# Vision tower on one core: where the token product stands between attention groups, and how many sigmoids empty four score banks

### What does this kernel compute?

```python
h = _L0_tok_ref(x, Wp, bp)             # einsum('bnd,ed->bne', patches, Wp) + bp; 196 tokens, 768 -> 192

# attention: 12 heads of 16
q, k, v = split_heads(x @ Wq.T + bq), split_heads(x @ Wk.T + bk), split_heads(x @ Wv.T + bv)
score = sigmoid(einsum('bhif,bhjf->bhij', q, k) / sqrt(192) + bias)
attn = einsum('bhij,bhjf->bihf', score, v)
o = attn.reshape(b, n, f) @ Wo.T + bo

h = layernorm(h + o)                   # then the slot experts (ffn) and a second layernorm
```

### What does the change do?

The first half of the token product moves from the end of a step to the next step, just ahead of the second half, behind the rest of attention. So both halves run as one group. The two sigmoids of a score group become one over four banks, and the counts that the waits compare with are halved.

```diff
@@ scores
-                    pe.wait_ge(sig_done, 12 * p.n + 6 * i + 2 * g)
+                    pe.wait_ge(sig_done, 6 * p.n + 3 * i + g)
@@ attend_main
-                pe.wait_ge(sig_done, 12 * p.n + 6 * i + 4)
+                pe.wait_ge(sig_done, 6 * p.n + 3 * i + 2)
@@ attend_rest
-                pe.wait_ge(sig_done, 12 * p.n + 12)
+                pe.wait_ge(sig_done, 6 * p.n + 6)
@@ step of TensorE
-            def step(p, first=False, next_too=True, second_too=True):
+            def step(p, first=False, next_too=True):
 
                 ahead = nxt(p)
                 scores(p, 0, 0)
                 if not first:
                     attend_rest(prv(p))
                 if next_too:
+                    tok_main(ahead, 0)
                     tok_main(ahead, 1)
                 scores(p, 0, 1)
...
                 scores(p, 1, 2)
                 attend_main(p, 1)
-                if second_too:
-                    tok_main(nxt(ahead), 0)
 
             pe.wait_ge(emb_in, 64)
             tok_main(at(0), 0)
...
             qk(at(0))
-            tok_main(at(1), 0)
             pe.wait_ge(const_in, CONSTS)
             step(at(0), first=True)
@@ sigmoid of ScalarE
-                for half in range(2):
-                    strips = slice(2 * half, 2 * half + 2)
-                    dst = sigM[:, strips, g] if g < 2 else sigL[i][:, :, half]
-                    fn(dst.rearrange("p a t n -> p a (t n)"), ps_sc[0:TP, strips, 0:TWO],
-                       ACT.Sigmoid, bias=abias, scale=float(D) ** -0.5).then_inc(sig_done, 1)
+                if g < 2:
+                    dst = sigM[:, :, g].rearrange("p (b c) t n -> p b c (t n)", b=2)
+                else:
+                    dst = sigL[i].rearrange("p c b t n -> p b c (t n)")
+                fn(dst, ps_sc[0:TP, :, 0:TWO].rearrange("p (b c) n -> p b c n", b=2), ACT.Sigmoid, bias=abias,
+                   scale=float(D) ** -0.5).then_inc(sig_done, 1)
```

More of the change, by code:

```diff
@@ L591, in _ @@
             step(at(IMG2 - 3))
-            step(at(IMG2 - 2), second_too=False)
-            step(at(IMG2 - 1), next_too=False, second_too=False)
+            step(at(IMG2 - 2))
+            step(at(IMG2 - 1), next_too=False)
             attend_rest(at(IMG2 - 1))
```

### What does the profiler show before the change?

How to read it: one execution, slowest core, us unless ns; L and a number is a source line. 1 busy time by engine, 2 the same in 40 slices (tenths; PEclk the granted TensorE clock), 3 DMA queues, 4 the chain that set the end, 5 groups by cost and what they waited for, 6 DMA issues and landing times.

```text
span 1304.2 us, 31460 instructions
## 1 busy us (share of the span) xinstructions
PE 1171.4 (90%) x11843; PEld 751.5 (58%) x11843; DVE 516.4 (40%) x1714; ACT 681.5 (52%) x1226; POOL 118.9 (9%) x265
## 2 busy tenths in 40 slices
PE   6999999999999999999999999589997888887552
PEld 3666666666666666666666666356663454444431
DVE  1133243233324323332432333478881111121897
ACT  2555555555555555555554555379992222222577
POOL 0000000000000000000000000022211000000420
PEclk9999999999999999999999999779999999999655
DMA  5121111112111111211211100021108999986453
GB/s 177 38 76 37 37 59 51 37 37 74 37 37 66 45 37 37 74 37 37 74 37 37 39 36 2 1 66 26 26 21 301 370 378 363 372 328 267 127 147 119
DMA packets 44816, 135.83 MB, mean 104 GB/s; under 512 B 5831, under 2 KB 32369, under 8 KB 32497
## 3 DMA queue, kind: packets, MB, share of 16 engines
q1 hardware_dynamic: 31792, 125.77, 26.2%
q10 hardware_dynamic: 12992, 9.64, 2.5%
HBM read 122.56 MB, written 12.83 MB: 104 GB/s over the span
## 4 chain that ended last, share of the span: by engine, by line
PE 72%; ACT 10%; DMA 10%; issue 3%; DVE 2%; ACTq 1%; SPq 1%; POOL 0%; DVEq 0%; POOLq 0%
PE psum L487 13%; PE psum L414 11%; DMA arena<-in_w 9%; PE psum L503 7%; PE psum L424 5%; PE psum L431 5%; ACT arena L939 4%; PE psum L435 4%; PE psum L468 4%; PE psum L518 4%; PE psum L541 3%; PE psum L715 3%; PE psum L546 3%; PE psum L473 2%; PE psum L696 2%
## 5 line engine op out<-in xcount | busy, mean ns | idle before, releaser
L770 ACT ACTIVATE arena<-psum,arena 98x784 f32<-98x784 f32 x384 | 329.8, 911 | 306.1 <-PE psum L487 306.1
L487 PE MATMUL psum<-arena 32*98 32x196 f32 x3072 | 177.8, 344 | 8.7 <-ACT arena L770 8.7
L1059 DVE TENSOR_TENSOR arena<-psum,arena 98x384 f32<-98x384 f32 x64 | 32.7, 553 | 335.2 <-PE psum L546 335.2
L487 PEld LDWEIGHTS psum<-arena 32*98 32x98 f32 x3072 | 115.1, 159 | 77.7 <-issue 76.4
L414 PE MATMUL psum<-arena 128*128 128x392 f32 x384 | 145.7, 515 | 10.0 <-DMA arena<-in_wv_lo 8.8
L414 PEld LDWEIGHTS psum<-arena 128*128 128x128 f32 x384 | 68.7, 192 | 66.6 <-issue 20.9
L503 PE MATMUL psum<-arena 98*32 98x196 f32 x2048 | 100.1, 335 | 0.0
L971 POOL COPY arena<-arena 98x768 f32 x32 | 26.4, 825 | 694.3 <-DVE arena L1059 694.3
L1044 DVE TENSOR_SCALAR arena<-psum,arena 64x392 f32<-64x392 f32 x64 | 43.3, 677 | 101.4 <-PE psum L435 100.9
L503 PEld LDWEIGHTS psum<-arena 98*32 98x32 f32 x2048 | 60.5, 110 | 32.5 <-issue 13.1
L740 PE MATMUL psum<-arena 64*98 64x192 f32 x256 | 46.7, 516 | 35.6 <-DVE arena L1258 28.1
(11 more groups left out here) (122 smaller groups left out, 1755.4 us busy)
## 6 DMA issues: line engine op xcount, KB each, us to landing
arena<-in_w SPq DMA_DIRECT2D x64, 1152.0 KB, 6.8
arena<-in_x SPq DMA_DIRECT2D x32, 1176.0 KB, 5.2
out<-arena ACTq DMA_DIRECT2D x32, 294.0 KB
arena<-logit_coefficients SPq DMA_DIRECT2D x64, 49.0 KB, 2.5
slot_outputs<-arena SPq DMA_DIRECT2D x32, 96.0 KB, 7.1
arena<-slot_outputs SPq DMA_DIRECT2D x64, 48.0 KB, 2.5
arena<-in_wp SPq DMA_DIRECT2D x1, 576.0 KB, 6.2
arena<-in_wqk SPq DMA_DIRECT2D x1, 192.0 KB, 5.7
```

The source lines that it names most:

```text
L487: last = mm(ps_sc[0:TP, c, t * NTOK:(t + 1) * NTOK], k_s[rows, cols(i, t)], qm[p.par][g][rows, i * NTOK:(i + 1) * NTOK], start=True, stop= ...
L770: fn(dst.rearrange("p a t n -> p a (t n)"), ps_sc[0:TP, strips, 0:TWO], ACT.Sigmoid, bias=abias, scale=float(D) ** -0.5).then_inc(sig_done, 1)
```

### How long did it take before?

| quantity | value |
|---|---|
| time, median of 3 | 1307.11 us (1305.96 to 1320.68) |
| profiled execution, its own time | 1305.98 us |
| its span | 1304.2 us |
| TensorE matmul busy in the span | 1171.4 us (90%) |
| ScalarE busy in the span | 681.5 us (52%) |
| VectorE busy in the span | 516.4 us (40%) |
| 200 to 300 us: TensorE / ScalarE / VectorE busy | 99.62 / 53.17 / 35.27 us |
| 200 to 300 us: granted TensorE clock | 1.00 |
| 800 to 860 us: TensorE busy, granted clock | 39.24 us, 0.77 |

### What was predicted before the run?

TensorE was taken to bound the attention stage. A 0.84 us stall per step, net 0.75 us at 30 borders, made 22.5 us less 0.15, giving 1329 us, range 1318 to 1338.

### What happened to the run time?

Slower: a run takes 2.2% more time than it did.

| quantity | before | changed |
|---|---|---|
| median beside each other | 1310.53 us (4 executions) | 1370.96 us (4: 1398.36, 1342.93, 1343.63, 1398.29) |
| ratio, first comparison | | 1.0222, 95% interval 1.0134 to 1.0311 |
| second comparison, median | 1310.73 us (7) | 1329.69 us (4: 1324.31 to 1337.61) |
| ratio, second comparison | | 1.0131, 95% interval 1.0096 to 1.0166 |

The kernel became slower. The ratios leave out executions more than 1.5% above the fastest of their kernel, such as the two of 1398 us, so they are smaller than the ratio of the two medians in the first comparison.

The account below looks back on a forecast made before the run.

Parts of the forecast that it names:

- a new wait in the attention stage: At each step border TensorE would want the score banks at 304.86 but get them at 305.70, a stall of 0.84 us.
- ScalarE can't start earlier: At the step's end ScalarE first writes out the next step's keys, so the last sigmoid cannot begin sooner.
- The sigmoid of four banks: In the attention stage, one sigmoid of twice the width should take 1559 ns, as 392 more elements cost 324 ns.
- The other distances between score groups inside a step: Elsewhere in a step the shorter sigmoid stays under TensorE's work; the closest other border keeps about 0.4 us of slack.
- 0.75 us at each of 30 borders: Net cost between attention steps, at 30 of 31 borders: 22.5 us, less 0.15 us at the last border.
- the delay from the sigmoid's end to the next scores: At the step border TensorE would resume 0.14 us after the sigmoid's end, as at the start (32.85 to 32.99).
- the merging: In the token product, one ending before scores goes, whose last matmul takes an estimated 0.09 us longer than the others.
- The other stages are untouched: Outside the attention stage, no time was added to the sum.
- A lowered clock: A lower granted TensorE clock after the stalls would push the kernel over 2% slower; slower had chance 0.27.

### Why was the prediction right about the new wait and wrong in its number?

The forecast was 1329 us, between 1318 and 1338; the first comparison measured a median of 1370.96 us. The forecast was one sum: a new wait in the attention stage, and nothing anywhere else.

**The main cause.** The change made the kernel slower because the half token product at the end of a step had covered ScalarE's last sigmoid. With it gone, TensorE waits at the border of two steps until the four score banks are emptied. In the traces the distance from the last scores of one step to the first of the next, less the half product, grew from 2.32 to 3.08 us; the first scores of all to the last took 799.4 us before and 815.4 and 816.2 us in two executions of the changed kernel, 16 to 17 us more. What the first comparison measured beyond that came from a longer low clock in the dispatch stage, which is told further down. Two runs and one reading of the traces tie the 16 to 17 us to this one place:

- With the wide sigmoid alone, and the half product back at the end of the step, the stage took 798.0 us.
- With the half product away but two of ScalarE's write-outs of keys (1.18 us together) moved behind that sigmoid, the stage took 802.4 us, and the kernel 1.0021 times the time of the kernel before (0.9963 to 1.0079), where the change alone had 1.0131 (1.0096 to 1.0166). The medians of all its executions and of the kernel before beside them, 1324.52 and 1318.59 us, are 5.9 us apart.
- The product itself didn't slow down: as one group it took 4.16 us, as two 4.36.

The half product moved with the two narrow sigmoids kept was not run, so what the wide sigmoid changes in the wait itself is known only from its length, 1.56 us where the pair took 1.71.

**What the prediction had right.** It said that TensorE bounds this stage, that the half product hid the sigmoid, that ScalarE can't start earlier for the keys ahead of it, and that a wait appears at each border. The sigmoid of four banks was put at 1559 ns from two narrower ones, and took 1569. The other distances between score groups inside a step kept their length, as said (4.11, 4.47, 3.15 and 4.54 us in both kernels).

**Terms that were too large.** The sum was 0.75 us at each of 30 borders, 22.5 us. The step really grew from 25.28 to 25.85 us, by 0.57. About half of the 0.18 us between them is the delay from the sigmoid's end to the next scores: I took 0.14 us from the first step, while inside the loop it was 0.05 (310.98 to 311.03); the wait itself came to 0.76 us (3.08 less 2.32) and not 0.84. The other half is the merging: I gave one group of twelve 0.09 us less than two of six, and it took 0.20 less. The second comparison's median of 1329.69 us lies beside the forecast of 1329 partly by luck: this term was 5 to 6 us too large, and the low clock in dispatch, which wasn't in the sum, can add as much or more.

**The step that failed.** "The other stages are untouched" was true of their instructions and false of their time. I took the 130.7 us that the dispatch stage had in one trace as a constant. A lowered clock stood in the prediction only as a sentence on how the time might pass 2%, as a result of the new waits, and with no time in the sum. In eight traces of six kernels the dispatch stage took 130.7, 143.5 (twice), 146.0 (twice), 146.1 (twice) and 203.5 us, as the granted TensorE clock stayed at 0.50, the 1.2 GHz level, for different lengths behind its start: about 13 us in the trace that I read, 44 to 51 in six others, and some 198 in one. In that last one TensorE was busy in 187.36 of the first 189.10 us and its 98x98 transposes took 372 ns in the median, 248 in the others. This gives the rest of the measured time: the changed kernel's two traced executions were 31.6 and 92.4 us longer than the trace of before, and of this 12.8 and 72.8 us lie in dispatch, 2.8 and 2.6 among the experts, and 15.7 and 16.7 in the attention stage.

**Is that clock a consequence of the change?** The runs don't show it. The unchanged kernel, traced again, had a dispatch stage of 146.0 us too, and 6 of its 40 executions took 1377 to 1385 us; with the wide sigmoid alone it was two of four (1377.70 and 1379.68). The unchanged kernel with 0.67 us more of matmuls in every step, and no new wait, had 146.1 us. So a dispatch stage of some 146 us needs neither the new wait nor the later start of dispatch. The long low clock was traced only once, in the changed kernel; that the unchanged kernel's executions of 1377 to 1385 us had one too is inferred from their mean granted clock over the span, 0.879 to 0.883, where the traced one had 0.884. How often it comes in each kernel can't be told from 2 of 9 and 6 of 40 executions.

The whole times fit this. Sorted by the mean granted clock over the span, which is on record for 36 of the unchanged kernel's 40 executions and for all nine of the changed one's, they fall into three groups:

| mean granted clock | unchanged kernel, median us | changed kernel, median us | difference |
|---|---|---|---|
| 0.946 to 0.953 (changed: to 0.948) | 1307.9 (21 executions) | 1329.5 (3) | 21.6 |
| 0.932 to 0.938 | 1320.6 (9) | 1340.3 (4) | 19.7 |
| 0.879 to 0.884 | 1382.8 (6) | 1398.3 (2) | 15.5 |

Within each group the changed kernel is 15 to 22 us slower; the groups are small and taken from several comparisons, and the 16 to 17 us of the attention stage lie within that. In the first comparison it had no execution in the highest group, while three of the unchanged kernel's four times (1305.96, 1307.11 and 1313.94 us) are like those of that group. That is why the median of 1370.96 us, half of whose executions took 1398 us, overstates the change; what the traces tie to the edit is the 16 to 17 us, 1.2 to 1.3% of the time, and the ratio of 1.0131 in a second comparison, some 17 us, is that. The first comparison's 1.0222 (1.0134 to 1.0311) sets changed executions at 0.932 to 0.934 of the clock mostly against shorter ones of the unchanged kernel, so by an estimate it holds some 13 us of dispatch besides (143.5 less 130.7).

**What stays open** is what sets the length of the low clock. The granted clock fell when TensorE stood idle for the tables (0.50 from 840 to 850 us in the first trace, with no or one matmul in each 5 us). The Trainium skill, "TensorE: Matmul & The Clock Gate", section "Part 1: The HAM clock gate" ("What's actually happening"), says that "the default state is throttled, and activity releases the throttle". The fall agrees with it. The return doesn't: at 100.00 us of work in 100 us the clock stayed at 0.50. And 14 matmul calls (28 matmuls in the trace) put into the idle stretch of the changed kernel held the clock at 1.00 until 865 us, yet it was 0.50 from 870 to about 910 us, and dispatch again took 143.5 us. A rival that no run tests is the kind of work: about 240 of the 514 matmuls between 900 and 1000 us are transposes. By itself it doesn't explain the low clock, as the same mix kept 1.00 once the clock had returned. The same page of the Trainium skill, under "Seeing it yourself", warns that the gate's trace events have been unreliable and that the gate has been seen stuck, at a level of one quarter, for 50 us and more. Here the level was 0.50, and the longer durations of the matmuls themselves (372 against 248 ns) show that it was real.

### What carries over to other kernels?

Work of the bounding engine that seems to stand in an odd place may be cover: before moving it, take the chain on the other engine (here keys, sigmoid, release) from the last start, and see whether its end falls behind the point at which the bounding engine would now ask. If a wait appears, first reorder the queue of the engine that releases it; here moving 1.18 us of write-outs behind the sigmoid gave back 13 of the 16 us. And a stage that isn't edited can still have different lengths in different executions: one trace is one sample of the clock, and a range has to leave room for that.

### What did the hardware show that I had not expected?

- A busy TensorE can stay at the low clock: 187.36 us busy in 189.10 us at a granted clock of 0.50, where the same program in another execution was back at 1.00 after some 44 us.
- Inside the loop it took 0.05 us from the sigmoid's end to the start of the matmul that waited for it, and 0.14 us in the first step (32.85 to 32.99 in the kernel before, 35.56 to 35.70 in the changed one).
- Twelve matmuls of 128x392 into one bank took 4.16 us to the next group's start as one group, and 2 x 2.18 us as two groups.
